# Routed rows sent two at a time behind the gate and up products of two shared blocks

## What was changed

`send_rows` now issues a part of a routed block's 16 sends, which it is told. In each shared block, GpSimd waits for each gate product and each up product, and issues sends behind it: in units 0 and 1 the last eight sends of the routed block before the previous one, two behind each product; in units 2 and 3 the first eight of the previous routed block, two behind each product. In block 8 (`NR`), the last one with sends, it issues all sixteen of routed block 7 in units 2 and 3, four behind each product. The step that computes the reciprocal deviation of the next routed block (`inv_std`) moves behind unit 1, and the clearing of a part of the accumulator, one DMA per block, now stands behind the sends of the whole block.

```diff
-                def send_rows(r):
-                    wait_apart(c, g_, (slots_cleared, 16 if clear_slots else 0), (slot_ready, r + 1))
-                    for j in range(TR):
-                        for k in range(K):
-                            g_.indirect_dma_start(
-                                out=xg, out_offset=bass.IndirectOffsetOnAxis(
-                                    ap=slot_now[r % HR][:, j * K + k:j * K + k + 1], axis=0),
-                                in_=hr[r % HR][:, j, :], in_offset=None, bounds_check=SLOTS - 1,
-                                oob_is_err=False).then_inc(rows_sent[r % HR], 16)
+                def send_rows(r, first, count):
+                    if first == 0:
+                        wait_apart(c, g_, (slots_cleared, 16 if clear_slots else 0), (slot_ready, r + 1))
+                    for at in range(first, first + count):
+                        j = at // K
+                        g_.indirect_dma_start(
+                            out=xg, out_offset=bass.IndirectOffsetOnAxis(ap=slot_now[r % HR][:, at:at + 1], axis=0),
+                            in_=hr[r % HR][:, j, :], in_offset=None, bounds_check=SLOTS - 1,
+                            oob_is_err=False).then_inc(rows_sent[r % HR], 16)
...
                 for b in range(NR + 1):
-                    if b + 1 < NR:
-                        inv_std(b + 1)
-                    if b >= 1:
-                        send_rows(b - 1)
+
+
+                    for u in range(UN):
+                        for half, full in enumerate((gate_full, up_full)):
+                            n = 2 * u + half
+                            if u < UN // 2 and 2 <= b:
+                                pool.wait_ge(full, b * UN + u + 1)
+                                send_rows(b - 2, TR * K // 2 + 2 * n, 2)
+                            if u >= UN // 2 and 1 <= b:
+                                pool.wait_ge(full, b * UN + u + 1)
+                                some = 4 if b == NR else 2
+                                send_rows(b - 1, some * (n - UN), some)
+                        if u == UN // 2 - 1 and b + 1 < NR:
+                            inv_std(b + 1)
                     if 1 <= b <= CLEARS:
                         clear_acc(b - 1)
```

## The program it belongs to

```python
x = x + 0.5 * ffn(layernorm(x))
x = x + mamba(layernorm(x))
x = x + 0.5 * ffn(layernorm(x))

# ffn, flat: 4096 x 512, E = 64 experts, K = 4 of them per token, CAP = 64 slots per expert
logits = flat @ router_w.T
topk_idx = top_k(logits + router_bias, K)
...
xg = flat[tok_table]                       # the rows of the tokens that an expert's slots hold
g = einsum('ecd,efd->ecf', xg, gate_w)
u = einsum('ecd,efd->ecf', xg, up_w)
y = einsum('ecf,edf->ecd', silu(g) * u, down_w)
out = zeros_like(flat).at[tok_table].add(y * w_table)
out = out + einsum('nsf,sdf->nd', silu(sg) * su, sh_down_w)   # sg, su: shared gate and up products
```

## The kernel as it stood

| | us |
|---|---|
| median of three runs | 2566.3 |
| lowest and highest of them | 2565.62 and 2574.21 |
| profiled execution, its own time | 2559.22 |
| profiled execution, span | 2557.6 |
| PE busy | 2366.7 (93% of the span) |
| DVE busy | 1403.1 (55%) |
| ACT busy | 940.0 (37%) |
| POOL busy | 683.0 (27%) |
| issues of sent rows on POOL, first FFN and second | 135.8 and 135.0, 128 each |

### One profiled run, no edit

How to read it: one execution, slowest core, us unless ns; L and a number is a source line. 1 busy time by engine, 2 the same in 40 slices (tenths; PEclk the granted TensorE clock), 3 DMA queues, 4 the chain that set the end, 5 groups by cost and what they waited for, 6 DMA issues and landing times. The chain is left out here.

```text
span 2557.6 us, 43548 instructions
## 1 busy us (share of the span) xinstructions
PE 2366.7 (93%) x16928; PEld 2096.3 (82%) x16928; DVE 1403.1 (55%) x3204; ACT 940.0 (37%) x1629; POOL 683.0 (27%) x524
## 2 busy tenths in 40 slices
PE   5999999999984999999999999996799999999995
PEld 5999998777774888888888888885799999777775
DVE  5767752222226677767777667674677674222221
ACT  4333332222315444444444444442433332223220
POOL 1244541111112122222222222221035454111111
PEclk9999999999997899999999999998899999999998
DMA  6734227777634110111111111111344232787868
GB/s 215 230 131 144 71 67 239 233 221 243 190 58 121 34 26 26 27 26 27 26 27 26 26 27 26 34 26 52 129 163 165 89 118 75 222 242 234 233 156 160
DMA packets 102779, 293.14 MB, mean 115 GB/s; under 512 B 22498, under 2 KB 22754, under 8 KB 91872
## 3 DMA queue, kind: packets, MB, share of 16 engines
q1 hardware_dynamic: 54944, 198.35, 22.5%
q0 software_dynamic: 47616, 91.79, 15.4%
HBM read 197.28 MB, written 151.80 MB: 136 GB/s over the span
## 5 line engine op out<-in xcount | busy, mean ns | idle before, releaser
L1251 PE MATMUL m_p_ab<-m_ht_hi,m_wi_hi 128*128 128x256 f32 (+1 forms) x1216 | 360.3, 296 | 26.6 <-ACT m_gate L1145 19.9
L1252 PE MATMUL m_p_ab<-m_ht_lo,m_wi_hi 128*128 128x256 f32 (+1 forms) x1216 | 345.4, 284 | 0.0
L1253 PE MATMUL m_p_ab<-m_ht_hi,m_wi_lo 128*128 128x256 f32 (+1 forms) x1216 | 345.0, 284 | 0.0
L1251 PEld LDWEIGHTS m_p_ab<-m_ht_hi,m_wi_hi 128*128 128x128 f32 (+1 forms) x1216 | 226.3, 186 | 37.3 <-ACT m_gate L1145 12.3
L1510 DVE SCALAR_TENSOR_TENSOR m_xt<-m_ssm,m_convw,m_xt 128x256 f32<-128x256 f32 x384 | 211.7, 558 | 40.5 <-ACT m_ssm L1170 31.4
L1252 PEld LDWEIGHTS m_p_ab<-m_ht_lo,m_wi_hi 128*128 128x128 f32 (+1 forms) x1216 | 226.4, 186 | 6.6 <-issue 5.1
L1253 PEld LDWEIGHTS m_p_ab<-m_ht_hi,m_wi_lo 128*128 128x128 f32 (+1 forms) x1216 | 226.5, 186 | 2.1
L1094 POOL TENSOR_TENSOR m_cdec<-m_cdec,m_ct 128x1024 f32<-128x1024 f32 x32 | 80.2, 2508 | 415.6 <-ACT m_cdec L1193 415.6
L365 POOL DMA_INDIRECT slot_rows<-hr_a,slot_now_a x128 | 135.8, 1061 | 63.1 <-issue 37.7
L365 POOL DMA_INDIRECT slot_rows<-hr_b,slot_now_b x128 | 135.0, 1054 | 64.1 <-issue 37.7
L569 PE MATMUL p_gate_b<-hts_hi_b,w_hi_b 128*128 128x256 f32 x512 | 148.1, 289 | 2.0 <-DVE hts_lo_b L824 1.9
(11 more groups left out here) (332 smaller groups left out, 6533.1 us busy)
## 6 DMA issues: line engine op xcount, KB each, us to landing
ew_a<-in_ew SPq DMA_DIRECT2D x32, 1536.0 KB, 7.4
ew_b<-in_ew SPq DMA_DIRECT2D x32, 1536.0 KB, 7.2
after_ffn<-zeros_a POOLq DMA_DIRECT2D x6, 2048.0 KB, 7.9
out<-zeros_b POOLq DMA_DIRECT2D x6, 2048.0 KB, 7.9
slot_rows<-zeros_a POOLq DMA_DIRECT2D x1, 8336.0 KB, 40.8
rows_a<-slot_rows SPq DMA_DIRECT2D x32, 260.5 KB, 8.3
rows_b<-slot_rows SPq DMA_DIRECT2D x32, 260.5 KB, 8.2
xr_a<-in_x SPq DMA_DIRECT2D x8, 1024.0 KB, 5.5
```

The source lines that it names most:

```text
L1251: t.matmul(out, l_hi, r_hi_, start=first, stop=False)
L1252: t.matmul(out, l_hi, r_lo_, start=False, stop=False)
L1253: return t.matmul(out, l_lo, r_hi_, start=False, stop=last)
```

## Expected

The prediction took TensorE as the limit in the routing blocks and the turn to the experts as on the path: 2566.3 us plus 2 x 3 us for the two FFNs gave 2572 us, range 2563 to 2581.

## Measured

Change in run time: +0.32%.

The kernel after took 2574.76 us (median of 41 runs, 2567.77 to 2582.23) against 2566.24 us for the kernel before (42 runs, 2558.22 to 2577.74). The ratio of after to before is 1.0032, with a 95% interval of 1.0024 to 1.0040: 8 us slower. The profiled execution of after has a span of 2574.6 us, that of before 2557.6. These are 17 us apart, twice the difference of the medians, because before's profile happened to catch one of its fastest runs (2559.22 us, where the lowest of 42 is 2558.22); so the two traces are compared stage by stage and not by their ends.

What follows compares the result with a forecast made beforehand.

Steps and rivals of the forecast that it cites:

- the class, within 0.5%: Whole kernel: change within 0.5% either way, chance 0.79; faster by over 0.5% had 0.08, slower by over 0.5% had 0.13.
- Spreading the sends gives nothing back: Blocks that route: TensorE is the limit, waiting only 1.8 us from 90 to 470 us, so spreading sends gains nothing there.
- The last send ends no earlier than 392.0, so the loads leave 5 to 6.5 us later: Turn to the experts: eight sends of 1.28 us follow the gate product done by 381.7; loads leave at about 394.
- TensorE will wait 2 to 4 us: First expert pair of each FFN: first weights land at about 402 us, while TensorE began its products near 400 before.
- The later pairs have slack enough not to repeat it: Expert pairs after the first in each FFN: enough slack that TensorE's wait does not recur; no size given.
- 2 x 3 = 6 us: Whole kernel: both FFNs pay 3 us at the turn to the experts, added in full to 2566.3 us.

## Looking back

### Why the prediction was right, and what it did not see

**The outcome.** Forecast were 2572 us, a change of +6 us, with a range of 2563 to 2581. Measured were 2574.76 us, a ratio of 1.0032 (1.0024 to 1.0040). The time, the direction and the class, within 0.5%, were right.

**The main cause.** The last routed rows are sent later, so the first loads of expert rows and weights leave 7.6 us later behind the same gate product, and TensorE stands still at the turn to the experts in both FFNs. In after's trace its interval from the last gate product before the turn to the first expert grew from 20.2 us to 23.8 in the first FFN and to 23.1 in the second, 6.5 us in all, where the kernel lost 8. That the loss hangs on the late turn is shown by taking it back alone: with the sends spread over blocks 1 to 7 but the last block's sent at once, the time was that of before (ratio 1.0000, 0.9987 to 1.0014). That a large delay reaches the end is shown too: with the last eight sends held until block 9's first products, TensorE waited 9.5 and 9.4 us for the rows, its intervals grew by 23.5 us, and the kernel by 24.1 us on average (ratio 1.0083, 1.0065 to 1.0100).

The late turn is not the whole account of the 8 us. Put alone into the kernel before, with all earlier sends left as bursts, it cost TensorE the same but the kernel only 1.9, 3.4 and 2.8 us on average in three trials (ratios 1.0006, 1.0010 and 1.0015, each with an interval that reaches 1). So only 2 to 3 us, hardly clear of the noise, are the late turn's own, and the rest of the loss appears only where the turn is late and the earlier sends are spread as well. How the two work together is not shown.

**"Spreading the sends gives nothing back."** Right. TensorE waited 1.8 us from 90 to 470 us before, and the same 1.8 us after apart from the new wait of 1.9. With the late turn taken out the ratio was 1.0000. That holds for the spreading by itself; the forecast did not ask whether it would cost something beside a late turn, and there it does.

**"The last send ends no earlier than 392.0, so the loads leave 5 to 6.5 us later."** The mechanism was right and the size a little low: the eight sends before the last eight still queued, the last ended at 392.04 + 0.98 = 393.0 us in a run that was 1.5 us early, so 12.8 us behind the gate product where the forecast had at least 10.3, and the load left 7.6 us later relative to that product.

**"TensorE will wait 2 to 4 us."** The size was right, and its parts were others. The forecast put the wait on the first weights, there at about 402 us and needed near 400. In the first FFN TensorE stopped for the rows, which landed at 397.0 us and held it up for 1.9 us. Behind that wait the granted clock fell to the 1.2 GHz level, 0.59 on average from 398 to 402 us, and the loss became 3.6 us; the weights had landed at 401.1 us and were not waited for. In the second FFN the clock stayed full, TensorE waited 1.8 us for the rows and 0.8 for the weights, and the loss was 2.9 us. So the wait for the rows carried most of it, and the low clock took the place of the wait for the weights and added 0.7 us. The forecast had no term for the clock and gave no size to the wait for the rows. That there is some slack it had right: a kernel whose first load was only 3.7 us late had turns of 20.2 us as before, and a ratio of 1.0008 (0.9992 to 1.0025).

**"The later pairs have slack enough not to repeat it."** Two profiles of the kernel after had waits for rows and weights later, 4.7 us (2.4 + 2.3) and 5.2 us. They are no part of the cause: one profile without the late turn had them too (5.1 us) in a kernel as fast as before, and with the load of a later block's tokens placed four parts later among SyncE's loads they were gone, while the kernel after still stood 11.4 us over a kernel before with the same edit.

**Right in part by luck.** The sum, 2 x 3 = 6 us, took it that what TensorE loses arrives at the end whole. TensorE's loss at the turns was 6.5, 6.4 and 5.5 us in three profiles of the kernel after (the third with the loads of tokens placed later), so this was sized well; the time went up by 8.2, 10.2 and 11.8 us on average in the same three trials. With the late turn alone TensorE lost 5.7, 6.3 and 6.1 us, and the time went up by 1.9, 3.4 and 2.8. The step from TensorE's loss to the time is thus too high by 3 us or so without the spreading and too low by 2 to 6 with it. The forecast of 6 us lies between the two, and for the kernel that was timed it was near.

**What stays open.** It is open why the same loss at the turn comes to 3 us with bursts and to 8 or more with spread sends. One place where the traces differ is the lag of the chain of adds, which GpSimd issues one behind the other and which the merging at the end waits for: 21.3 to 22.3 us behind the last expert in three profiles of the kernel after, 18.2, 22.7 and 9.7 in three of the late turn alone, 16.9 and 17.5 in two of before. From the merging's start to the end it is always 58 to 59.5 us. Why earlier spreading of sends should make that lag longer when the turn is late is not shown, and the lag was 22.6 us in one kernel that took the time of before, so it is a lead and not a cause. The Mamba layer and what lies around it differ by up to 10 us between profiles too, so single profiles cannot settle it.

### What to carry to other kernels

Work that is off the critical path for seven rounds can be on it in the eighth: pacing a queue is free while its consumer is a whole stage away, but the last round should go out as fast as it can. Read the slack at that hand-over from the trace before adding waits to it. Here, in the kernel before, the first rows landed at 388.14 + 3.8 = 391.9 us and were used at 396.5, and the first weights landed at 388.52 + 7.2 = 395.7 and were used at 399.9: a little over 4 us each. A loss that a trace shows at one place is not yet the kernel's loss: here the same 6 us at the turns came to 3 us or to 8 and more, by what else was changed. And where a serial chain of transfers closes the program, a profile of a single run can be off by more than the effect: compare stages, and let many runs decide on the sum.

### What the runs showed of the hardware that was not expected

- After a wait of only 1.9 us TensorE was granted mostly the 1.2 GHz level for some 4 us in the first FFN; behind waits of 1.8 and 0.8 us in the second it kept the full clock (1.00 in every window from 2168 to 2192 us). The six profiles with this late turn hold twelve such waits for the rows, of 1.6 to 1.9 us. Behind three of them the clock was low, with windows at 0.50, and these turns took 23.8 us; behind the other nine it was full, and they took 22.9 to 23.6. After the wait of 9.5 us the clock was at 0.50 and 0.59 for 6 us. So one and the same short gap is followed by a low clock in some executions and not in others, and here that cost under 1 us each time.
- An add into DRAM of one pair's 128 rows, where it was released by the one before, followed it by 5.7 to 5.8 us at the end of the second FFN in the profile of before, with the DMA engines 34 to 37% busy (as from 2482.24 to 2487.97 us), and by 7.1 to 11.9 us in the loaded stage, at 71 to 97% (as from 2370.25 to 2382.14). The Trainium skill, in "Trainium Kernel Development and Optimization" under "Key Constraints", says that DMAs issued from the SyncE, ScalarE and GpSimd queues all run on the same 16 DMA engines and interleave. The spacings agree with that, with one exception in after's profile (5.7 us at 84%); no run here took the loads away to prove it.
- In a second profile of the kernel after, a wait in SyncE's instructions for one add held back loads that had nothing to do with it for up to 20 us (2429.52 to 2449.74 us), and TensorE waited 5.2 us behind it in that execution. Taking such waits away did not make the kernels faster on average: before stood at a ratio of 1.0001 (0.9987 to 1.0016) without them, and the kernel after at 11.8 us over before, against 10.2 with them.
